# Unread products on TensorE in a router's first stage, and a TensorE transpose for a second tile

## The diff under test

It has five parts. (1) After `ranks(1)` TensorE runs 160 products of 64 columns into bank 1, and after the product at line 585 it runs 36 products of 128 columns into bank 3; nobody reads either. (2) Tile 1's rows are transposed by TensorE too, after fc1 of tile 0, and copied by ScalarE between the two gelu halves of tile 0; SyncE's DMA transpositions start with tile 2. (3) Units 0 and 1 of the weights are split in pieces of 1024 columns: ScalarE runs unit 0's two pieces, the first of unit 1, the copy of tile 0's rows, and the second piece of unit 1. (4) The Gelu that loads the table moves ahead of `column_rows(3)`. (5) Semaphore counts follow.

```diff
-        FIRST_UNITS = 2
+        FIRST_BY_PE = 2
+        NARROW, WIDE = 160, 36
...
-            return (i // NX + (1 if i % NX else 0)) * 16
+            return (i // NX + (1 if i % NX >= FIRST_BY_PE else 0)) * 16
...
-            for i in range(1, TILES):
+            for i in range(FIRST_BY_PE, TILES):
...
             ranks(0)
+            pe.wait_ge(ident_ready, 1)
             transpose_weights(3)
...
             ranks(1)
+            pe.wait_ge(xT_sb, 2 * NG)
+            for n in range(NARROW):
+                pe.matmul(bank[1][:, 0:P // 2], ident_h[:, :], ident_h[:, 0:P // 2], start=True, stop=True)
             ranks(2)
...
             pe.matmul(bank[6][:, 0:PER_RANK], tokens_at[:, :], is_col[:, 0:PER_RANK], start=True, stop=True).then_inc(fetch_ps, 1)
-            pe.wait_ge(ident_ready, 1)
-            pe.wait_ge(xg_in[0], 16)
-            for n in range(2 * KC):
-                mm = pe.matmul(bank[5][:, n * P:(n + 1) * P], xg_h[:, 0, n * P:(n + 1) * P], ident_h[:, :], start=True, stop=True)
-            mm.then_inc(x0_ps, 1)
+            for n in range(WIDE):
+                pe.matmul(bank[3][:, 0:P], ident_h[:, :], ident_h[:, :], start=True, stop=True)
+
+            def transpose_rows(i):
+                pe.wait_ge(xg_in[i], 16)
+                for n in range(2 * KC):
+                    mm = pe.matmul(bank[5][:, n * P:(n + 1) * P], xg_h[:, i, n * P:(n + 1) * P], ident_h[:, :],
+                                   start=True, stop=True)
+                mm.then_inc(x0_ps, 1)
+
+            transpose_rows(0)
+
+            def unit_ready(k):
+
+                if k < 2:
+                    pe.wait_ge(half_lo, 2 * k + 2)
+                else:
+                    pe.wait_ge(w_lo, k - 1)
...
-                    if i == 0:
-                        pe.wait_ge(x0_sb, 1)
+                    if i < FIRST_BY_PE:
+                        pe.wait_ge(x0_sb, i + 1)
...
-                if c == 0 and (i == 0 or unit_for(i) != unit_for(i - 1)):
-                    pe.wait_ge(w_lo, unit_for(i) + 2)
+                if i == 0 and c == 0:
+                    pe.wait_ge(half_lo, 3)
+                if i == 0 and c == FC // 2:
+                    unit_ready(1)
...
                 tile(i, ws[i + 2], ws[i + 1], ws[i])
+                if i == 0:
+                    transpose_rows(1)
...
+            def first_hi(k, half, at):
+                if k == 1 and half == 0:
+                    act.wait_ge(half_lo, 1)
+                c = slice(half * (UNIT // 2), (half + 1) * (UNIT // 2))
+                act.activation(whalf[:, bass.ds(at[1], 1), c].rearrange("p a n -> p (a n)"),
+                               wreg[:, bass.ds(at[0], 1), c].rearrange("p a n -> p (a n)"),
+                               ACT.Copy, scale=W_SCALE).then_inc(half_hi, 1)
...
             column_rows(2, ((4, 5), (6, 7)))
+            act.activation(tg_gelu[:, :], gcol[:, :], ACT.Gelu)
             column_rows(3, ((0, 1), (2, 3), (4,)))
...
-            weights_hi(0, (first_two[0], NU))
-            act.activation(tg_gelu[:, :], gcol[:, :], ACT.Gelu)
-            act.wait_ge(x0_ps, 1)
-            act.activation(xT[:, 0, :, :, :].rearrange("p a k q -> p (a k q)"), bank[5][:, :], ACT.Copy).then_inc(x0_sb, 1)
-            weights_hi(1, (first_two[1], first_two[0]))
+            first_hi(0, 0, (first_two[0], NU))
+            first_hi(0, 1, (first_two[0], NU))
+            first_hi(1, 0, (first_two[1], first_two[0]))
+
+            def copy_rows(i):
+                act.wait_ge(x0_ps, i + 1)
+                act.activation(xT[:, i, :, :, :].rearrange("p a k q -> p (a k q)"), bank[5][:, :], ACT.Copy).then_inc(x0_sb, 1)
+
+            copy_rows(0)
+            first_hi(1, 1, (first_two[1], first_two[0]))
...
                 gelu(i, 0)
+                if i == 0:
+                    copy_rows(1)
...
+            def first_lo(k, half, at):
+                v.wait_ge(half_hi, 2 * k + half + 1)
+                if k == 1 and half == 0:
+                    v.wait_ge(half_lo, 2)
...
-            weights_lo(0, (first_two[0], NU))
+            first_lo(0, 0, (first_two[0], NU))
+            first_lo(0, 1, (first_two[0], NU))
...
             fetch(0)
-            weights_lo(1, (first_two[1], first_two[0]))
+            first_lo(1, 0, (first_two[1], first_two[0]))
+            first_lo(1, 1, (first_two[1], first_two[0]))
...
-                if i == NXG:
-                    pool.wait_ge(x0_ps, 1)
-                if i > NXG:
+                if NXG <= i < NXG + FIRST_BY_PE:
+                    pool.wait_ge(x0_ps, i - NXG + 1)
+                if i >= NXG + FIRST_BY_PE:
                     pool.wait_ge(xT_in[(i - NXG) % NX], transposed(i - NXG))
```

More of the change, by code:

```diff
@@ L254, in flamingo_block @@
         w_in = [sem(f"w_in{u}") for u in range(NU)]
+        half_hi = sem("half_hi")
+        half_lo = sem("half_lo")
         w_hi = sem("w_hi")
@@ L607, in fc1 @@
                     if i == 0 or unit_for(i) != unit_for(i - 1):
-                        pe.wait_ge(w_lo, unit_for(i) + 1)
+                        unit_ready(unit_for(i))
                 if c % (FC // 2) == 0 and i >= 2:
@@ L623, in fc2 @@
                     pe.wait_ge(y_biased, i - 1)
-                if c == 0 and (i == 0 or unit_for(i) != unit_for(i - 1)):
-                    pe.wait_ge(w_lo, unit_for(i) + 2)
+                if i == 0 and c == 0:
+                    pe.wait_ge(half_lo, 3)
+                if i == 0 and c == FC // 2:
+                    unit_ready(1)
+                if c == 0 and i > 0 and unit_for(i) != unit_for(i - 1):
+                    unit_ready(unit_for(i) + 1)
                 if c % (FC // 2) == 0:
@@ L801, in unit_regions @@
                 return region_now[0], put
+            def first_hi(k, half, at):
[5 more added lines that the diff above has]
+                               ACT.Copy, scale=W_SCALE).then_inc(half_hi, 1)
             def weights_hi(k, at):
-                if k >= 1:
-                    act.wait_ge(w_lo, k)
+                if k == 2:
+                    act.wait_ge(half_lo, 4)
+                else:
+                    act.wait_ge(w_lo, k - 2)
                 act.activation(whalf[:, bass.ds(at[1], 1), 0:UNIT].rearrange("p a n -> p (a n)"),
@@ L1293, in unit_regions @@
                 return region_now[0], put
+            def first_lo(k, half, at):
+                v.wait_ge(half_hi, 2 * k + half + 1)
+                if k == 1 and half == 0:
+                    v.wait_ge(half_lo, 2)
+                c = slice(half * (UNIT // 2), (half + 1) * (UNIT // 2))
+                low = slice(UNIT + half * (UNIT // 2), UNIT + (half + 1) * (UNIT // 2))
+                v.scalar_tensor_tensor(out=whalf[:, bass.ds(at[1], 1), low].rearrange("p a n -> p (a n)"),
+                                       in0=wreg[:, bass.ds(at[0], 1), c].rearrange("p a n -> p (a n)"), scalar=W_SCALE,
+                                       in1=whalf[:, bass.ds(at[1], 1), c].rearrange("p a n -> p (a n)"),
+                                       op0=ALU.mult, op1=ALU.subtract).then_inc(half_lo, 1)
             def weights_lo(k, at):
-                v.wait_ge(w_hi, k + 1)
+                v.wait_ge(w_hi, k - 1)
                 v.scalar_tensor_tensor(out=whalf[:, bass.ds(at[1], 1), UNIT:2 * UNIT].rearrange("p a n -> p (a n)"),
```

## What the kernel has to compute

```
x = x + tanh(g_xattn) * attention(layernorm(x), ctx, ...)   # top 2 of 64 masked sets
logits = layernorm(x) @ gate_w + gate_b                     # 8 experts
top_val, top_idx = top_k(logits, 2); score = softmax(top_val)
comb[e, t] = score of expert e for token t * alpha[e]
for e in 0..7:                                              # F = 1024, H = 256
    h = gelu(xf @ fc1_w[e] + fc1_b[e])
    out += (h @ fc2_w[e] + fc2_b[e]) * comb[e][:, None]
x = x + tanh(g_ffn) * out
```

## Baseline

| | us |
|---|---|
| median of three runs | 307.38 |
| span of the profiled execution (first to last instruction) | 304.3 |
| own time of the profiled execution | not listed; the median is 3.1 above its span |
| TensorE busy | 251.6 (83% of the span) |
| VectorE busy | 213.1 (70%) |
| ScalarE busy | 177.5 (58%) |
| GpSimd busy | 147.2 (48%) |
| first fc1 product of tile 0 starts at | 78.89 |
| first fc1 product of tile 1 starts at | 84.35 |

### Profiler output for the unedited kernel

The page is one execution under the profiler, slowest core; times in us unless marked ns, Lnnn a source line. Parts: engine busy times, 40 slices in busy tenths (PEclk is TensorE's granted clock), DMA queues, the critical chain, the costliest instruction groups (busy, mean ns, idle before and its releaser), DMA issues.

```text
span 304.3 us, 9126 instructions
## 1 busy us (share of the span) xinstructions
PE 251.6 (83%) x3075; PEld 235.6 (77%) x3075; DVE 213.1 (70%) x701; ACT 177.5 (58%) x491; POOL 147.2 (48%) x122
## 2 busy tenths in 40 slices
PE   2999534241799999999999999999999999999910
PEld 2998433231689989999999999999999999989900
DVE  4899999896789778686677768677866555455500
ACT  2144878776574766856766685676666545555400
POOL 2121148994524556677545464454536355444240
PEclk9999855555599999999999999999999999999995
DMA  6999999996414444474534454455454536452320
GB/s 179 336 375 377 378 371 378 377 322 214 106 34 77 73 72 70 73 83 80 97 63 74 88 74 80 80 77 69 77 84 74 87 55 94 69 77 32 37 31 3
DMA packets 47262, 41.06 MB, mean 135 GB/s; under 512 B 23569, under 2 KB 43794, under 8 KB 47090
## 3 DMA queue, kind: packets, MB, share of 16 engines
q1 hardware_dynamic: 39088, 29.75, 33.0%
q0 software_dynamic: 7488, 10.39, 23.1%
q10 hardware_dynamic: 642, 0.33, 0.4%
HBM read 26.10 MB, written 9.37 MB: 117 GB/s over the span
## 4 chain that ended last, share of the span: by engine, by line
PE 60%; DVE 12%; DMA 6%; issue 3%; ACT 3%; POOL 1%; DVEq 0%; POOLq 0%; ACTq 0%
PE bank L615 30%; PE bank L631 29%; DMA out_dram<-xn,add_at 4%; DMA xs<-xrows,fetch_at 1%; DVE rows L1052 1%; DVE wreg L1061 1%; DMA xTp<-xs 1%; ACT wreg L806 1%; ACT rows L877 1%; DVE xs L1031 1%; DVE earlier L1105 1%; DVE wreg L1297 1%; DVE gmark L1095 1%; POOL out_dram L1529 1%; POOL xs L1521 1%
## 5 line engine op out<-in xcount | busy, mean ns | idle before, releaser
L615 PE MATMUL bank<-xTp,wreg 128*128 128x128 f16 x1872 | 155.3, 221 | 1.4 <-ACT xTp L866 0.7
L631 PE MATMUL bank<-wreg,rows 128*128 x936 | 150.5, 273 | 0.3 <-DVE rows L1434 0.3
L615 PEld LDWEIGHTS bank<-xTp,wreg 128*128 x1872 | 131.1, 99 | 9.6 <-issue 1.4
L877 ACT ACTIVATE rows<-bank,maskbias 128x128 f32<-128x128 f32 x312 | 88.9, 371 | 42.1 <-PE bank L615 21.6
L1529 POOL DMA_INDIRECT out_dram<-xn,add_at x39 | 66.7, 1711 | 88.1 <-DMA out_dram<-xn,add_at 48.8
L631 PEld LDWEIGHTS bank<-wreg,rows 128*128 128x128 f16 x936 | 79.1, 98 | 4.3 <-issue 0.4
L1432 DVE TENSOR_SCALAR rows<-rows 128x512 f16<-128x512 f32 x78 | 36.5, 468 | 41.6 <-ACT rows L877 41.5
L1521 POOL DMA_INDIRECT xs<-xrows,fetch_at x39 | 47.1, 1206 | 23.2 <-issue 11.3
L1434 DVE SCALAR_TENSOR_TENSOR rows<-rows 128x512 f16<-128x512 f32 x78 | 54.0, 693 | 2.7
L1297 DVE SCALAR_TENSOR_TENSOR wreg<-wreg (+1 forms) x16 | 36.7, 2292 | 13.9 <-ACT wreg L806 13.3
L885 ACT ACTIVATE xn<-xn,maskbias 128x256 f32<-128x256 f32 x39 | 20.0, 513 | 36.9 <-DVE xn L1423 36.8
(11 more groups left out here) (202 smaller groups left out, 208.0 us busy)
## 6 DMA issues: line engine op xcount, KB each, us to landing
wreg<-in_L_ffn_fc_w_dram SPq DMA_DIRECT2D x16, 1024.0 KB, 12.7
xrows<-rows SPq DMA_DIRECT2D x4, 528.0 KB, 6.4
xs<-in_x_dram SPq DMA_DIRECT2D x4, 512.0 KB, 9.3
out_dram<-xs SPq DMA_DIRECT2D x4, 512.0 KB, 9.1
xs<-in_L_ffn_fc_b_dram SPq DMA_DIRECT2D x1, 1024.0 KB, 5.7
xs<-xrows,fetch_at POOLq DMA_INDIRECT x39
out_dram<-xn,add_at POOLq DMA_INDIRECT x39
xTp<-xs SPq DMA_TRANSPOSE x38, 3.2
```

Source lines behind the costliest of these rows:

```text
L615: mm = pe.matmul(put, w, xT[:, i % NX, x_part, k, :], start=(k == 0 and n == 0), stop=(k == KC - 1 and n == 2))
L631: mm = pe.matmul(yb, h, w, start=(c == 0 and n == 0), stop=(c == FC - 1 and n == 2))
L877: op = act.activation(h32[i % 2][:, f * P:(f + 1) * P], bank[2 * (i % 2) + half][:, c * P:(c + 1) * P], ACT.Gelu, bias=b1cur[:, i % NX, f: ...
```

## On the chip

The kernel now needs 0.64% less time.

The changed kernel takes 304.85 us (median of 15 runs), beside 306.56 us for the kernel before in as many. The medians differ by 1.7 us. The ratio is 0.9936, with a 95% interval of 0.9914 to 0.9959: 2.0 us faster, between 1.3 and 2.6. Forecast were 305.2 us and 2.2 us.

The account below looks back on a forecast made before the run. The prediction took the start of tile 1's first product as the bound: 82.1 for 84.35 (82.5 less 0.4), 2.2 us earlier. Span 304.3 - 2.2 = 302.1, plus a 3.1 offset, gave 305.2 us, range 303.8 to 307.5.

Parts of the forecast that it names:

- Only tile 1's start counts: TensorE is busy from 84.35 us on, so bringing tile 1's first product forward reaches the end in full.
- Narrow products: Behind ranks(1): 160 products at 0.054 us, then 0.028, end near 55.8, cost nothing and speed ranks(2) by 0.4.
- Wide products: From about 73.0 us: 36 products take 3.8 us, nothing is late, and the clock rises near 76 to 78.
- the term of 0.25: Transposition of tile 0's rows and its copy, 1.27 us, take about 0.25 less at the raised clock.
- the 0.4: ranks(2) at full clock lets VectorE start earlier: 0.4 us, bounds 0 and 0.5.
- Fc1 and handover: Fc1 of tile 0 runs 78.65 to 81.45; TensorE's transposition and ScalarE's copy of tile 1's rows end at 82.5.
- rival (1): Clock not up during fc1 of tile 0, or falls again before it: 306.2 to 307.5 us, chance 0.20.
- (2): Narrow products behind ranks(1) don't raise the clock: 1.0 us lost, 0.4 not won, 306.6 us, chance 0.08.
- (3): Clock stays up from the narrow products on, speeding ranks(3) and the table's last products: 304.4 us, chance 0.15.
- (4): Narrow products not cheap, ranks(2) 3.3 us late, 308.5, or with no clock rise 9.5 late, 315; chance 0.07.
- (5): Tile 0's fetch shut out by VectorE's weight split, rows 1.2 or 2.3 us late: 306.4 to 307.5, chance 0.03.
- the two things that end together at 84: Tile 1's DMA transposition and tile 0's slow fc1, ahead of tile 1; removing one alone gives 0.3 us.

Follow-up runs that it names:

- 3: Kernel before plus only the 160 narrow and 36 wide unread products, tile 1's rows still by DMA transposition: 309.41 us, ratio 1.0059.
- 8: Changed kernel plus 40 unread fp16 products of 128 columns at the very start: 306.37 us, ratio 0.9971.
- experiment 1: Changed kernel without its 160 narrow products: 304.87 us, ratio 0.9943.
- 2: Changed kernel without its 36 wide products: 307.43 us, ratio 0.9995.
- 4: Changed kernel without any unread products, narrow or wide: 307.90 us, ratio 1.0032.
- 7: Changed kernel with more unread products of 64 columns in bank 3, 120 ahead of ranks(3) and 60 ahead of token_table(3): 307.92 us, ratio 1.0028.
- 10: Changed kernel with tile 1's rows transposed inside fc1 of tile 0, plus 40 unread products at the start: 306.31 us, ratio 0.9984.
- 12: Changed kernel with tile 1's rows transposed inside fc1 of tile 0, and 44 wide products instead of 36: 305.48 us, ratio 0.9950.
- 6: Changed kernel with its 160 narrow products made 128 columns wide: 307.21 us, ratio 1.0017.
- 5: Changed kernel with units 0 and 1 of the weights split whole again: 305.36 us, ratio 0.9951.
- 9: Changed kernel with tile 1's rows transposed by TensorE after the third of tile 0's eight fc1 chunks: 303.65 us, ratio 0.9918.
- 11: Changed kernel with 18 wide products instead of 36: 307.46 us, ratio 1.0011.

## Review

### Why the prediction was right, point by point

- **Only tile 1's start counts.** 204.94 of 205.65 us before, 204.72 of 205.23 after. Over the experiments the time goes with the distance to about 1 us, except in 3, where tile 1 itself ran slow, and in 8, whose runs are wide apart.
- **Narrow products.** Priced at 0.054 and 0.028 us: 82 in 4.30 us and 82 in 2.40 us are 0.052 and 0.029. The clock rose 4.3 us after their start and they ended ahead of `ranks(2)`, which waited only for VectorE. Worth, by the idle time ahead of `pick_slots`, 0.43 (0.4 forecast); by experiment 1, 0.34. The Trainium skill gives, in "TensorE: Matmul & The Clock Gate", section "Wait — 56ns, not 53.3ns?", about 62 ns per product where the sequencer decodes in software. It did not bind here, as the 0.029 of these rows shows; no run shows which way these products were decoded.
- **Wide products.** A rise by 76 to 78 was forecast and came at 78.9 on this profile's axis, which is 1.26 us late there (1.69 less the 0.43 won), so at 77.6. Tile 0 started 30.18 behind `ranks(1)` for 30.85: 0.67 gained, where 0.4 and 0.25 make 0.65. That agreement is partly luck. The transposition of tile 0's rows and its copy took 1.18 (78.73 to 79.91) for 1.27, so the term of 0.25 is 0.09: TensorE saved 0.15 and then waited 0.05 longer for ScalarE. The lookup product came 24.33 behind `ranks(1)` (74.06 - 49.73) for 24.78 (72.82 - 48.04), which is the 0.4, measured 0.45. The remaining 0.13 is that the rows landed sooner, 4.67 behind this product for 4.80, which I had not forecast and which experiments 1, 2 and 4 show as well (4.69, 4.69 and 4.71), 4 without any unread product.
- **Fc1 and handover.** From tile 0 to tile 1 3.86 for 5.46, 1.60 gained; forecast were 78.65 to 82.5, 3.85. Fc1 took 2.95 (2.8 forecast), the pause 0.69. Tile 2 waited neither for its transposition nor for the table: it started at 87.80, 4.03 behind tile 1 as before.
- **The sum.** 2.27 for 2.2. The absolute time came out by two errors that offset each other. I put 3.1 us around the span, where it is 1.7 in the changed kernel and 1.7 to 2.2 in the runs of the kernel before, whose profile was thus of a run of 306.0 to 306.5 and not of 307.38. The median of the first three runs is 0.8 above that of all 15, 306.56; and the medians differ by 1.7, not by 2.2. So the forecast of 305.2 lies 0.35 above the measured median. Two sums in the text are slightly off and carry nothing: the low end of rival (1) is 305.9 by its own terms (82.8 for 82.1), not 306.2, and the price from which the kernel is over 1% slower is 0.080.
- **Rivals.** (1), the clock lost before or in fc1, is real: the profiles of experiments 7, 10 and 12 show it, though that of the changed kernel does not. It may have come in some of its timed runs, of which no trace was kept. (2) and (3) did not come; 7 tried for (3) and lost. (4) is right as far as it was tried: with 128 columns `ranks(2)` is late, and the kernel is no faster than before. (5) was not seen for tile 0: 1.53 for 1.52. The Trainium skill's "SBUF — State Buffer", section "SBUF: two separate sides", describes a lock of which the first to start keeps the other out. Tile 1's fetch agrees, 2.46 beside a whole split, 0.96 beside pieces. VectorE's side of it does not show: the first piece started at 76.08 inside tile 0's fetch (75.40 to 76.93) and took 1.23, and the second started together with tile 1's fetch, at 77.23, and took 1.26. It cost nothing here.
- **A step that was incomplete.** I held that taking away one of the two things that end together at 84 gives 0.3 us. Experiment 3 removed the slow fc1 alone, and the kernel is 0.6% slower instead: I had not asked what the clock does in the wait that a faster fc1 opens.

### What to carry to other kernels

Where a pause ahead of a long run of products leaves TensorE at the low clock, unread products can buy the full clock, if they fit under a wait that exists anyway, keep TensorE busy up to the work, and leave no new wait behind the first fast piece; in experiment 3 a fast piece followed by a pause of 3.4 us lost more than it won. Compare profiles from an event behind which they differ by the change alone, since the clock in an unchanged stretch can move the whole axis by more than the change is worth.

### What the runs showed of the hardware that was not expected

**The first stage has two forms.** With the same instructions the clock fell near 24 us and rose again near 31 in four profiles (the changed kernel and experiments 2, 3, 6), and stayed up until about 36 in eight (before, 1, 4, 5, 7, 9, 11, 12; 8 and 10 have other products ahead of it). `ranks(1)` starts at 49.40 us on average in the four and at 48.25 in the eight: 1.15 us, about half of the effect studied. The change is not the cause, since seven of the eight have it or most of it. The timed executions of the kernel before fit two forms as well: beside the experiments there are 104, and the 24 with a mean granted clock of at most 0.892 have a median of 307.4 us, the 70 with at least 0.900 one of 306.3. They have no traces. Which form a run takes goes with when the clock first rose, by the clock records of the traces: 16.7 to 17.4 us in the four, 18.5 to 19.7 in the eight. What sets that moment is open.

**The page's PEclk is not to be trusted at the start.** It reads 1.00 in the first slices, but the kernel before takes 1.94 us for the eight transpositions at 5.49 and the kernel with a warm start 1.07 for the same eight at 5.58, 0.8 us after a record of its clock's rise. So before the first record, a rise at 18.84 in the kernel before, TensorE ran at its low level, 1.2 GHz, for these products at least. My prediction read that profile as if the clock had been up from the start and had risen once, at 83.70; it had risen twice. The first row of TensorE before:

```profile
5.49 1.94 PE L424 MATMUL bank<-ident,xs 128*128 128x128 f32 x8 [5.49 <-DMA xs<-in_x_dram]
```
